# Grouping the P times V matmuls of the first attention loop by two and by one, instead of one a step

**Trace summary.** How to read it: one execution, slowest core, us unless ns; L and a number is a source line. 1 busy time by engine, 2 the same in 40 slices (tenths; PEclk the granted TensorE clock), 3 DMA queues, 4 the chain that set the end, 5 groups by cost and what they waited for, 6 DMA issues and landing times. The chain is left out here.

```text
span 430.4 us, 7546 instructions; the slowest of 8 cores (423.2 to 430.4 us)
## 1 busy us (share of the span) xinstructions
PE 382.7 (89%) x2991; PEld 180.9 (42%) x2991; DVE 299.5 (70%) x460; ACT 252.5 (59%) x376; POOL 222.2 (52%) x245
## 2 busy tenths in 40 slices
PE   0599959999999999999998998979988998999986
PEld 0365513333323333333345546733444554555443
DVE  5949758988898887873016455976878989980164
ACT  2432326877787776768745125335776786799152
POOL 8207012976975677662220006387879576498120
PEclk9999969999999999999999999986999999999999
DMA  8947953011021112100000013721131222200400
GB/s 170 286 147 154 146 135 106 3 51 50 26 61 30 47 37 74 50 26 2 2 0 2 0 28 94 225 81 43 39 139 61 99 69 97 98 20 15 168 0 24
DMA packets 15333, 31.26 MB, mean 73 GB/s; under 512 B 1891, under 2 KB 4221, under 8 KB 15293
## 3 DMA queue, kind: packets, MB, share of 16 engines
q1 hardware_dynamic: 15299, 30.79, 26.0%
HBM read 29.17 MB, written 1.62 MB: 72 GB/s over the span
## 5 line engine op out<-in xcount | busy, mean ns | idle before, releaser
L525 DVE TENSOR_REDUCE a_mpart<-a_ps 128x2 f32<-128x1024 f32 x96 | 113.5, 1221 | 20.5 <-PE a_ps L648 19.3
L442 ACT ACTIVATE a_p<-a_ps 128x1024 f32<-128x1024 f32 (+1 forms) x104 | 104.8, 1022 | 38.4 <-PE a_ps L675 36.7
L1321 POOL TENSOR_TENSOR loan<-loan 128x512 f16<-128x512 f32 (+1 forms) x60 | 72.4, 1216 | 28.4 <-ACT loan L1408 27.4
L689 PE MATMUL a_ps<-a_p,a_v 128*32 128x256 f32 (+1 forms) x832 | 66.2, 391 | 0.2 <-ACT a_p L442 0.2
L1604 PE MATMUL a_ps<-a_q,a_k 98*128 98x512 f16 (+1 forms) x180 | 52.1, 400 | 0.8 <-ACT a_q L1388 0.8
L1462 DVE TENSOR_REDUCE a_mpart<-a_ps 128x1 f32<-128x512 f32 (+1 forms) x64 | 39.3, 636 | 16.5 <-PE a_ps L1575 15.8
L1618 PE MATMUL a_ps<-loan,a_v 128*97 128x512 f16 (+1 forms) x180 | 48.9, 383 | 0.1
L1407 ACT ACTIVATE loan<-a_ps 128x512 f32<-128x512 f32 (+1 forms) x60 | 36.4, 606 | 20.9 <-PE a_ps L1618 17.4
L675 PE MATMUL a_ps<-a_q,a_k 64*128 64x512 f16 (+1 forms) x208 | 41.0, 391 | 1.5 <-DVE a_mpart L525 0.8
L648 PE MATMUL a_ps<-a_k,a_q 64*128 64x512 f16 (+1 forms) x224 | 34.7, 342 | 7.8 <-ACT a_p L442 3.3
L1408 ACT ACTIVATE loan<-a_ps 128x512 f16<-128x512 f32 (+1 forms) x60 | 36.3, 605 | 0.0
(11 more groups left out here) (239 smaller groups left out, 604.4 us busy)
## 6 DMA issues: line engine op xcount, KB each, us to landing
a_k<-in_ctxT SPq DMA_DIRECT2D x4, 800.5 KB, 13.8
a_aT<-in_wq SPq DMA_DIRECT2D x12, 256.0 KB, 2.7
a_stage<-in_wo SPq DMA_DIRECT2D x12, 256.0 KB, 3.2
f_raw<-in_Wd SPq DMA_DIRECT2D x4, 688.0 KB, 7.6
f_raw<-in_Wg SPq DMA_DIRECT2D x5, 512.0 KB, 3.6
f_raw<-in_Wu SPq DMA_DIRECT2D x5, 512.0 KB, 3.5
a_k<-a_k_parts SPq DMA_DIRECT2D x6, 200.1 KB, 9.0
a_v<-in_wq SPq DMA_DIRECT2D x1, 1024.0 KB, 18.7
```

The source lines that it names most:

```text
L442: act.activation(p_buf[0:n, e % NP, :, :], psum[0:n, bank:bank + 2, :], ACT.Exp, scale=float(HD) ** -0.5).then_inc(s_exp, 1)
L525: ins = dve.tensor_reduce(parts[:, :, m], psum[:, bank:bank + 2, 0:ln], AX, ALU.max)
L689: ins = pe.matmul(oT[row:row + VW, :], v_all[0:n, t, s * NG + g, :], p_buf[0:n, e % NP, s, r * QL:(r + 1) * QL], start=t == 0, stop=t == T ...
L1321: pool.tensor_tensor(p16[0:n, buf, 1, :], p32[0:n, buf, :], p16[0:n, buf, 0, :], ALU.subtract).then_inc(s_plo, 1)
```

**Timings so far.**

| what | value |
|---|---|
| time, median of 3 (range) | 430.03 us (429.51 to 431.78) |
| the profiled execution: its time, its span on the slowest core | 432.25 us, 430.4 us |
| spans of the 8 cores | 423.2 to 430.4 us |
| the loop's P times V matmuls, first to last start | 64.9 to 219.2 us |
| busy in the stretch 110 to 130 us (of 20.00): TensorE, VectorE, ScalarE | 19.31, 17.81, 15.22 us |
| the same in 150 to 170 us | 19.30, 16.02, 14.24 us |
| the exponentials L442: count, busy | 104, 104.8 us |
| the maxima's reductions L525: count, busy | 96, 113.5 us |
| idle before the reductions L525, most of it ended by | 20.5 us, TensorE's L648 |

**Task.**

```python
q = jnp.einsum('bqd,hd->bqh', x, wq).reshape(B, Qlen, N_HEADS, HEAD_DIM)    # 32 heads of 16
k = jnp.einsum('bkd,hd->bkh', encoder_hidden_states, wk)...                  # 8 key heads, 1601 keys
v = jnp.einsum('bkd,hd->bkh', encoder_hidden_states, wv)...
...
scores = jnp.einsum('bhqd,bhkd->bhqk', q, k) / np.sqrt(HEAD_DIM).astype(np.float32)
attn = jax.nn.softmax(scores.astype(jnp.float32), axis=-1).astype(q.dtype)
out = jnp.einsum('bhqk,bhkd->bhqd', attn, v)
...
x = x + _L0_xattn_ref(_layernorm(x, axis=-1), ctx_4096, ...)   # the change acts here
x = x + _L0_ffn_ref(_layernorm(x, axis=-1), ...)
x = x + _L1_xattn_ref(_layernorm(x, axis=-1), ctx_4096, ...)
x = x + _L1_ffn_ref(_layernorm(x, axis=-1), ...)
```

**Modification.** In the loop over the 104 steps, P times V no longer runs once a step. In steps with e % 3 == 0 none runs; in those with e % 3 == 1 those of steps e-2 and e-1 run one after the other, ahead of the maximum where both are of one phase, else behind it; in those with e % 3 == 2 that of step e-1 runs, behind the maximum. Nothing is added or left out.

```diff
                 if e + 1 < NE:
                     score(e + 1)
+                due = ((), (e - 1 - LAG, e - LAG), (e - LAG,))[e % 3]
+                early = [k for k in due if k >= 0 and e % 3 == 1 and due[0] % T and k // T == due[0] // T]
+                late = [k for k in due if k >= 0 and k not in early]
+                for k in early:
+                    p_v(k)
                 for turn in plan[e]:
                     if turn[0] == "M":
                         take_turn(turn)
-                if e >= LAG:
-                    p_v(e - LAG)
+                for k in late:
+                    p_v(k)
                 for turn in plan[e]:
                     if turn[0] == "S":
                         take_turn(turn)
@@ -767,7 +772,7 @@
                         take_turn(turn)
                 if e in spare_at:
                     spare_ops(*spare_at[e])
-            for e in range(NE - LAG, NE):
+            for e in range(NE - LAG - (NE % 3 == 1), NE):
                 p_v(e)
```

**Effect.** Run time went up by 1.4%.

The changed kernel took 438.17 us (median of 4 runs, 436.79 to 438.82), the kernel before 430.9 us (4 runs). The ratio is 1.0135, 95% interval 1.0102 to 1.0169: slower, by about 5.8 us, clear of the noise though under 2%.

The account below looks back on a forecast made before the run. TensorE was taken to bound steps with half a filler, VectorE's reductions those without. 6 us gained against 7 lost gave about +1 us, shifts and phase ends another 1: 432 us, range 425 to 438.

Parts of the forecast that it names:

- steps without a filler: About 14 groups of three such loop steps: the pair delays its maximum, 4.2 us instead of 3.7, 7 us lost.
- shifts and phase ends: Where loop phases end, the pair comes late and scores wait longer: another 1 us lost.
- the term of 6 us gained: About 20 joins near fillers or in the last phase: 0.3 us gained each, 6 us in all.
- the estimate of 0.43: TensorE in the loop: eight matmuls following eight of their kind cost 0.43 us, the group's 0.64 less a drain.
- some waits for the exponential removed: At joins near fillers or in the last phase: fewer such waits, part of the 0.3 us taken per join.
- The way from P times V to the next scores: TensorE in steps without fillers: the rest of the step from P times V on, taken as 0.61 us.
- the drain of 0.2 us: TensorE: the difference between one matmul pair's 0.38 us and its 0.23 spacing, subtracted from the group's 0.64.
- the exponentials' third buffer costs little: ScalarE in the loop: the pair frees the buffer at 0.9 us, about when the previous exponential is done.
- the late maximum: In steps without fillers the pair ahead holds its maximum to 1.3 us; scores three steps on wait until 4.1 us.
- The strongest way to the other side: After each filler the ring's slack swallows the late maximum, losses vanish and joins count: 424 us.

**Why the prediction was right or wrong.**

The change ran P times V of the first attention loop in twos and ones, two groups in three steps, instead of once a step. (Besides P times V, a step holds the scores, a "maximum", which is a pair of matmuls whose result VectorE reduces for the next phase, and in some steps a filler, six matmuls that belong to a later part of the kernel. Scores and maxima take turns in a ring of three pairs of PSUM banks.) Forecast were 432 us, 2 more than the 430.03 us of the kernel before, with a range of 425 to 438 and slower the likeliest at 0.41; measured were 438.17 us, ratio 1.0135. The direction held; the time lies 0.2 us above the range, and the ratio makes the loss 5.8 us where 2 were forecast.

**Main cause.** TensorE's saved work is smaller than the waits that the uneven order makes. P times V, once a step, lay in time in which TensorE would have waited anyway for VectorE's reduction of a maximum (1.22 us each, one a step) or for ScalarE's exponential (1.02 us). Taken out of one step it leaves a wait there; put into another it delays that step's maximum and what hangs on it. In the traces TensorE's work in the loop fell from 141 to 138 us, and its waiting rose from 15.4 to 23.7, of which the wait before the scores from 2.8 to 11.0 (work is here the shortest distance between the starts of two such groups of matmuls that any trace shows, wait what lies above it, both on one core). Of these 11.0 us, 5.6 ended with a reduction and 4.0 with another instruction of VectorE, the 0.7 us cast that the first scores of a phase need; before the change it was 1.2 and none. That VectorE's reductions set both was shown by shortening them: with 0.69 us for 1.22 (half of the columns left out) the changed kernel's wait before the scores was 2.6 us, and its loop 1.2 us shorter than that of the kernel before with the same reductions, instead of 5.8 longer.

**Met in the sum, in part by luck: steps without a filler.** The forecast said that a pair of P times V ahead of the maximum makes three such steps take 4.2 us instead of 3.7, because two reductions of 1.22 us have to follow before the next scores, and that this loses 7 us in 14 such groups. The mechanism is there: VectorE ran dry for 0.68 us and the scores then waited for its second reduction. The 15 groups of three steps went from 3.95 to 4.41 us on average, which is 6.9 us in all, and with the short reductions the same groups lost 0.3 us. But it isn't 0.5 us each. Single groups lost from 0.02 to 1.08 us; steps 13 to 15, which took 4.18 us as forecast, had taken 4.15 before, and more than the forecast was lost where a phase ends and the cast stands behind a reduction (steps 10 to 12 from 3.94 to 5.02). The forecast put 1 us at shifts and phase ends as a term of its own; the wait for the cast alone was 4.0 us. That all groups together come to 6.9 is more agreement than the working deserved.

**Wrong: the gain.** The step that failed is the term of 6 us gained, 0.3 us for each of about 20 joins (one P times V right behind another) near fillers or in the last phase. These groups gave back 1.4 us together, and 1.9 even with the short reductions. Two things were mis-sized. A group of 8 that follows another starts 0.45 us after it, close to the estimate of 0.43, and a join saves 0.2 us where scores or maxima follow; but a step with a filler then goes from the maximum's form straight to the filler's at 0.31 us instead of 0.22, so that groups of three steps with fillers gained 0.13 (5.59 to 5.46 us) or 0.04 us only. And "some waits for the exponential removed" didn't happen: the wait before the maxima was 9.8 us before and 9.5 after. -1.4 + 6.9 and the 0.4 us of the loop's last two steps make 5.9 us, and the loop of that core grew by 6.0 (5.8 in the median of the cores).

**Small slips in the working.** The way from P times V to the next scores was taken as 0.61 us from one place, where the scores' weight load had waited for a reduction; the shortest in the traces is 0.55. And the drain of 0.2 us was read from 0.38 us less 0.23, which is 0.15 and would have made a second group of 8 cost 0.49 us; measured were 0.45 from start to start.

**The same step, by experiment.** With the change made only in the groups with fillers and in the last phase, the kernel took 433.5 us beside 432.5: no gain even there. A step before the filler, where VectorE's reduction is waited for, gives up its P times V and becomes 0.37 us shorter in the place looked at; the step with the filler, bound by TensorE, takes it over for 0.54 (1.65 us from scores to filler, against 1.11). With the change made only in the other groups it took 436.7 beside 433.3.

**Right: the exponentials' third buffer costs little.** The profile after seems to speak against it, with 16.9 us in which ScalarE waited for P times V to free a buffer; the pair freed it 1.03 us after the scores ahead of it, not 0.9, and ScalarE stood 0.77 us idle there. With a fourth buffer that wait was gone and the ratio to the kernel before 1.0134, the same.

**Too narrow: the late maximum as mechanism.** The forecast blamed the place of the pair ahead of the maximum. With the pair behind it, and four buffers, the kernel was as slow, 1.0151: the wait before the scores was 5.1 us, that for the exponentials before the maxima 17.1, where four buffers with the pair ahead had 12.6 and 7.0. So it is the unevenness that costs, in both places tried. That every cycle of the ring is found is not claimed: which of the waits ends last at each phase end was read in a few places only.

**The strongest way to the other side,** 424 us because slack after each filler would swallow the late maximum, didn't come: the group of steps right behind the first phase's filler (from step 7) went from 3.80 to 4.29 us.

The Trainium skill, in TensorEngine Tiling (Array Packing), "Key Properties", says that a change of tiling mode drains TensorE. The trace agrees: a row-tiled pair, of scores or of a maximum, follows its like after 0.22 us, P times V follows it after 0.31, and a row-tiled pair follows P times V after 0.55, where a second P times V follows after 0.45. The saving is thus real, but 0.2 us for each of 34 joins would be 7 us; the measured work fell by 3.

**What to carry to other kernels.**

Before work of a busy engine is bunched to save the price of switching, look at what the engine would do in the steps that lose it: where another engine's 1.2 us a step set the pace, a step that could have become 0.6 us shorter (0.31 + 0.55 - 0.22) became so by 0.37 in the place looked at, and the step that took the work over paid its full 0.54. In this ring of three an even order was worth more than a cheaper one as long as the reductions took 1.22 us; with 0.69 us it no longer was. A wait that looks large on an engine off the cycle (16.9 us of ScalarE here) is no evidence by itself; give it a buffer and see. And before a trace's example is taken for the price of a change, look up what the same steps took before it: here the example that fitted the forecast had cost nothing.

**What the runs showed of the hardware.**

Eight column-tiled float32 matmuls of 256 columns (four of the kernel's calls, each two instructions in the trace) took 0.64 us to their end and sixteen 1.07 us, so the second eight cost 0.43 us. The distance between starts was 0.22 us from one row-tiled pair of 512 columns to the next, 0.31 from such a pair to column-tiled or full-size matmuls, and 0.55 from P times V to row-tiled or full-size matmuls, against 0.46 to the shift's matmuls, which are column-tiled too; that going on to full-size matmuls costs the 0.31 too was not expected. Halving a VectorE maximum from 1024 to 512 columns per partition brought it from 1.22 to 0.69 us. The loop is reproducible to the cores: from the first scores of the second phase to those of the third it took 18.8 us before and 19.6 us after on all eight of them.
